# Routing logits of the experts in plain fp32, from an fp32 copy of the turned rows

**Profile.** One profiled execution on the slowest core, in us unless ns is written; L12 is line 12 of the kernel. 1 busy time (PEld: TensorE's weight loads), 2 busy tenths in 40 slices (PEclk: granted clock), 3 DMA queues, 4 the chain that ended last, 5 costly groups with the idle time before them and its releaser, 6 DMA issues.

```text
span 1147.9 us, 22452 instructions
## 1 busy us (share of the span) xinstructions
PE 1094.6 (95%) x7000; PEld 960.5 (84%) x7000; DVE 856.0 (75%) x2566; ACT 696.2 (61%) x1303; POOL 752.8 (66%) x811
## 2 busy tenths in 40 slices
PE   4899999999999999999999889999799999999997
PEld 3699999998999999999998778887678788877875
DVE  3788878877788878877877677776377777777776
ACT  3566666666666666766665555555466666666654
POOL 5778877877788778777876424552166566656665
PEclk9999999999999999999999899999899999999999
DMA  8400000010000000000000112111033334343432
GB/s 237 116 1 1 1 29 2 1 29 3 1 2 28 2 1 28 3 1 2 1 1 1 29 28 56 28 49 34 22 116 114 120 110 130 114 119 105 130 117 74
DMA packets 44186, 57.05 MB, mean 50 GB/s; under 512 B 6888, under 2 KB 20656, under 8 KB 44080
## 3 DMA queue, kind: packets, MB, share of 16 engines
q1 hardware_dynamic: 44080, 55.74, 16.2%
HBM read 46.80 MB, written 2.62 MB: 43 GB/s over the span
## 4 chain that ended last, share of the span: by engine, by line
PE 89%; DVE 4%; ACT 2%; POOL 2%; issue 2%; DMA 1%; SPq 0%; POOLq 0%; DVEq 0%; ACTq 0%
PE bank L1618 15%; PE bank L1787 15%; PE bank L1620 15%; PE bank L1619 15%; PE bank L1613 5%; PE bank L1774 4%; PE bank L1843 4%; PE bank L1760 4%; PE bank L1808 2%; PE bank L1752 2%; PE bank L1833 1%; PE bank L1829 1%; PE bank L1689 1%; POOL gated L885 1%; PE bank L1657 1%
## 5 line engine op out<-in xcount | busy, mean ns | idle before, releaser
L885 POOL TENSOR_TENSOR gated<-silu,spread 128x512 f32<-128x512 f32 x128 | 165.3, 1294 | 121.1 <-ACT silu L1148 105.1
L742 POOL TENSOR_TENSOR y_lo<-y,y_hi 128x512 fp32r<-128x512 f32 x96 | 123.2, 1283 | 117.3 <-ACT y_hi L941 117.3
L1787 PE MATMUL bank<-w,hid 128*128 128x128 f32 x1536 | 186.8, 275 | 1.2 <-DVE hid L1209 0.6
L1787 PEld LDWEIGHTS bank<-w,hid 128*128 128x128 f32 x1536 | 178.9, 192 | 2.4 <-DVE hid L1209 1.2
L948 ACT ACTIVATE leaky<-bank 128x512 f32<-128x512 f32 x192 | 115.1, 599 | 97.1 <-PE bank L1620 90.1
L1524 DVE TENSOR_TENSOR eh_lo<-bank,eh_hi 128x512 fp32r<-128x512 f32 x136 | 93.5, 688 | 65.4 <-ACT eh_hi L1138 64.8
L1209 DVE TENSOR_TENSOR hid<-bank,leaky 128x512 f32<-128x512 f32 x192 | 130.0, 680 | 4.8 <-ACT leaky L948 4.1
L1138 ACT ACTIVATE eh_hi<-bank 128x512 fp32r<-128x512 f32 x136 | 81.4, 598 | 70.4 <-DVE bank L1569 68.3
L939 ACT ACTIVATE y<-bank,ln_cols 128x512 f32<-128x512 f32 x96 | 75.3, 785 | 77.3 <-PE bank L1613 75.9
L1618 PE MATMUL bank<-y_hi,w_hi 128*128 128x512 f32 x240 | 105.0, 437 | 8.4 <-POOL y_lo L742 5.0
L1148 ACT ACTIVATE silu<-bank 128x512 f32<-128x512 f32 x136 | 81.1, 596 | 41.1 <-PE bank L1620 39.0
(11 more groups left out here) (263 smaller groups left out, 3111.8 us busy)
## 6 DMA issues: line engine op xcount, KB each, us to landing
spread<-comb_rows SPq DMA_DIRECT2D x256, 128.0 KB, 2.9
q_stack<-qp_hi SPq DMA_DIRECT2D x64, 64.0 KB, 2.0
q_stack<-qp_lo SPq DMA_DIRECT2D x32, 64.0 KB, 2.0
out_x<-final SPq DMA_DIRECT2D x7, 256.0 KB, 2.9
w_in<-in_L_attn_w SPq DMA_DIRECT2D x6, 256.0 KB, 2.6
w<-in_L_attn_w SPq DMA_DIRECT2D x6, 256.0 KB, 3.5
X<-in_x SPq DMA_DIRECT2D x2, 256.0 KB, 3.4
ctx_rows<-in_ctx SPq DMA_DIRECT2D x1, 512.0 KB, 11.4
```

What stands on the lines that cost most here:

```text
L742: pool.tensor_tensor(lo[:], y[:], hi[:].bitcast(F32), ALU.subtract).then_inc(s_lo, 1)
L885: pool.tensor_tensor(gated[:, at, :], silu[:, at, :], spread[:, p % SPREADS, :], ALU.mult).then_inc(mx["gated"], 1)
L1787: ins = pe.matmul(res_ps[:, t, :], hid[:, c, t * P:(t + 1) * P], w_2[par(n3)][:, c, :], start=(c == 0), stop=(c == FC - 1))
```

**Old kernel.**

- time, median of 3 runs: 1149.29 us (1147.9 to 1150.81)
- the profiled execution's own time: 1150.16 us
- span in its profile: 1147.9 us
- mean granted PE clock: 0.99
- PE busy: 1094.6 us (95%)
- DVE busy: 856.0 us (75%)
- POOL busy: 752.8 us (66%)
- ACT busy: 696.2 us (61%)
- PE on the chain that ended last: 89%

**Reference program.**

```python
flat = hidden_states.reshape(-1, d)             # 4096 x 128
logits = flat @ gate_w.T                        # 4096 x 32
scores = jax.nn.sigmoid(logits)
topk_w, topk_i = _group_topk(scores)            # 4 of 8 groups, then 8 of 32 experts
topk_w = topk_w / jnp.clip(topk_w.sum(axis=-1, keepdims=True), 1e-12)
combine = jnp.zeros((T, E), flat.dtype).at[jnp.arange(T)[:, None], topk_i].add(topk_w)
def body(acc, expert):                          # every expert on every token
    wg, wu, wd, w = expert
    h = jax.nn.silu(flat @ wg.T) * (flat @ wu.T)
    return (acc + w[:, None] * (h @ wd.T), None)
...
out = out + shared
```

**Patch.** The routing weights are kept as fp32 and not as two parts. At block 5 ACT copies the turned rows to a new fp32 buffer `xb_t`, waits for its own copy, and makes the high part from it; DVE makes the low part from the copy too. The logits are one plain fp32 matmul for each of the four tiles, where they were three of parts, and they wait for the first copy. Two spacers keep the other buffers where they were.

```diff
-        gate_hi = sb("gate_hi", [P, EXPERTS], F32R)
-        gate_lo = sb("gate_lo", [P, EXPERTS], F32R)
+        gate_t = sb("gate_t", [P, EXPERTS])
+        sb("space5", [P, EXPERTS])
...
+        own("space6", [P, 3600])
+        xb_t = own("xb_t", [P, GTOK])
...
-        turn_jobs += [([(gate_rows[:], 0, EXPERTS)], [(gate_hi[:], gate_lo[:], 0, EXPERTS)])]
+        turn_jobs += [([(gate_rows[:], 0, EXPERTS)], [(gate_t[:], None, 0, EXPERTS)])]
...
             def expert_in_act(n, stage):
                 if stage == 0:
                     act.wait_ge(mx["t"], n.done())
-                    act.activation(xb_hi[n.slot(2)][:], misc_ps(n), ACT.Copy).then_inc(mx["xhi"], 1)
+                    act.activation(xb_t[:], misc_ps(n), ACT.Copy).then_inc(mx["xhi"], 1)
+                    act.wait_ge(mx["xhi"], n.done(2, 1))
+                    act.activation(xb_hi[n.slot(2)][:], xb_t[:], ACT.Copy).then_inc(mx["xhi"], 1)
...
             def rows_low(n):
 
-                dve.wait_ge(mx["xhi"], n.done())
-                dve.tensor_tensor(xb_lo[n.slot(2)][:], misc_ps(n), xb_hi[n.slot(2)][:].bitcast(F32), ALU.subtract).then_inc(mx["xbt"], 1)
+                dve.wait_ge(mx["xhi"], n.done(2))
+                dve.tensor_tensor(xb_lo[n.slot(2)][:], xb_t[:], xb_hi[n.slot(2)][:].bitcast(F32), ALU.subtract).then_inc(mx["xbt"], 1)
...
             def expert_in(n, stage):
-                hi, lo = xb_hi[n.slot(2)], xb_lo[n.slot(2)]
...
                 elif stage == 1:
-                    pe.wait_ge(mx["xbt"], n.done())
+                    pe.wait_ge(mx["xhi"], n.done(2, 1))
                     for t in range(GT):
-                        rows = slice(t * P, (t + 1) * P)
-                        ins = parts(logit_ps(n)[:, t, :], hi[:, rows], lo[:, rows], gate_hi[:], gate_lo[:], True, True)
+                        ins = pe.matmul(logit_ps(n)[:, t, :], xb_t[:, t * P:(t + 1) * P], gate_t[:], start=True, stop=True)
                     ins.then_inc(mx["logit"], 1)
```

**Effect.** The kernel needs nearly the same time, 0.26% more.

The change took 1152.61 us (median of 8 runs, 1150.11 to 1153.52) against 1148.92 us before (8 runs, 1147.58 to 1150.81). The ratio, taken over all of these runs and not from the two medians (they alone would give 1.0032), is 1.0026, with a 95% interval of 1.0015 to 1.0038: 3.0 us slower, between 1.7 and 4.4.

What follows compares the result with a forecast made beforehand. PE was taken to bound nearly every expert-stage block, except just behind the logits, where a chain through ACT does. 6 x 0.3 + 0.6 - 0.4 = 2.0 us more gave 1151.3 us; predicted 1151.0, range 1147.5 to 1153.5 (8 in 10).

Steps and rivals of the forecast that it cites:

- The direction: Whole kernel: 2.0 us more; slower by over 0.3% had a chance of 0.18, faster by over 0.3% 0.10.
- the mechanism: Behind the logits, a chain through ACT's table loads sets PE's wait at block 10; ACT's extra 0.60 us copy delays it.
- the saving on PE is lost in the wait: Logits and block 10: PE arrives 0.4 us earlier, the product does not, so the wait grows by what the logits save.
- POOL, busy with the power operation of a norm, hides half of the copy: Silu of block 6: POOL is busy until 962.58, so 0.3 us passes on in six groups, 0.6 in one without that operation.
- the first group, prepared in the cross attention, keeps the 0.4 us saved on PE: Logits of the group prepared in the cross attention: only there may PE's saving of 0.4 us stay.
- The path to the other side: ACT's slack before the table load absorbs the copy and PE's 3.3 us saving is kept: 1146.0 us.
- the sum: Whole kernel: 6 x 0.3 + 0.6 - 0.4 = 2.0 us more, 1151.3 us.
- all of PE's 8.4 us of waits come from the chain behind the logits: Expert stage: PE's 28 waits for DVE's product come to 8.4 us, about 1.2 us for each of seven groups.

**Why the prediction was right.**

The prediction said 1151.0 us (1147.5 to 1153.5) and a change within 0.3%, with a chance of 0.72; the change measured 3.0 us slower by its ratio (1.7 to 4.4), 1152.61 us. The direction, the range and the mechanism held. That the change stays within 0.3% held narrowly: it measured 0.26%, with an interval up to 0.38%.

- The main cause: ACT copies the turned rows once more, 0.63 us, ahead of silu of block 6. From there the delay goes through POOL's scaling, DVE's product and ACT's high part of it to the first of two table loads, through the sigmoid to silu of block 8, and so to the up product of block 10, which PE must wait for. With this copy alone added, and the logits as they were, the kernel took 1.0026 times the time before (1.0014 to 1.0038), the same as with the whole change; with the splits into parts moved on to block 14 and the logits in plain fp32 it took 1.0006 times (0.9994 to 1.0019).
- That the saving on PE is lost in the wait: right. The logits went from 1.26 to 0.81 us (0.85 was forecast), PE arrived earlier and waited more. With a third of the short matmuls left out and nothing else changed, the block that holds them got shorter by 0.44 us in the fourth group, the block with the wait longer by 0.48, and the expert stage stayed at 311.5 us.
- That POOL, busy with the power operation of a norm, hides half of the copy, so that 0.3 us of delay is left in six groups, and 0.6 in the first, which has no such operation: right in four of the six and in the first. From the turned rows to the table load it was 4.99 to 5.02 us before and 5.28 to 5.31 after in the last four of these groups; in the first 5.57 and 6.15. In the second and third group that delay was larger, 4.80 us before and 5.21 to 5.22 after, but there PE had not waited at block 10 at all (2.09 to 2.10 us), so that some of it met slack: these groups grew by 0.33 and 0.31 us, near the forecast for another reason.
- The groups as a whole grew by 0.29 to 0.35 us in five of the six and by 0.55 in the first. The fifth grew by 0.58 where 0.3 was forecast: its block 13 took 2.83 us and not 2.51, and did so in all runs that had the extra copy at block 5 (2.81 to 2.83). In these three runs, and in none of the other five, DVE stood still for 0.21 us there and waited for nothing that the profile shows, just ahead of the product that PE waits for:

```profile
1018.26 0.69 DVE L1528 TENSOR_TENSOR eh_lo<-bank,eh_hi 128x512 fp32r<-128x512 f32 x1 [0.21 <-issue]
1018.87 0.69 DVE L1573 TENSOR_TENSOR bank<-gated,bank 128x512 f32<-128x512 f32 x1
```

  Why DVE stands still there is open.
- That the first group, prepared in the cross attention, keeps the 0.4 us saved on PE: about right, 0.30 us from its turned rows to the first gate product (25.75 to 25.45 us). The expert stage grew by 2.77 us, so that the profiles give 2.77 - 0.30 = 2.5 us in all, against 2.0 forecast. The rest of the difference between the two profiled spans (3.9 us) lies ahead of this: with the change the cross attention's first matmuls came 2.6 us later (637.99 against 635.41 us) and its first step was 1.3 us shorter (30.20 against 31.50). Two kernels whose program is the same as the change's up to there had 635.12 and 30.22 us (silu in place of the sigmoid) and 635.25 and 32.73 us (splits at block 14), so that this varies from profile to profile. That it is no part of the effect is likely, not shown.
- The path to the other side, 1146.0 us with the copy absorbed by slack on ACT and PE's saving kept: the copy's 0.63 us was absorbed only in part, in the fourth group 0.29 us of it reached the table load. When the loads are taken out of both kernels, with silu in place of the sigmoid (which gives other scores), it does come about: the change is then 2.9 us faster, 1144.47 against 1147.36 us.
- One reading did not hold, though no term of the sum hung on it: that all of PE's 8.4 us of waits come from the chain behind the logits, 1.2 us in each of seven groups. In the second and third group they came to 0.5 us each, all of it at blocks 12 and 13. Without the table loads 4.0 us of the idle time went, and only 2.0 us of time: the waits at blocks 12 and 13 stayed, and the ones that went had been noted ahead of a weight load, where 0.35 us of idle time had lengthened the block by 0.17 us. An expectation of 6 to 8.4 us built on that sum missed for these two reasons.

The trace of the change also bears on a price in the Trainium skill. Each table load took 1.28 us, and the next instruction of ACT followed within 0.02 us. "ScalarE: Activation LUTs", section "What ACT_TABLE_LOAD costs", gives about 1283 ns for the load, which agrees, and about 1380 ns of drain on top for every switch, which these rows do not show: load, sigmoid, load and the start of silu lie within 2.88 us (965.31 to 968.19 before, 967.93 to 970.81 after). The measurement decides here: a switch cost this kernel 1.28 us of ACT's time.

**What to carry to other kernels.**

An engine that is 95% busy may still not be what a given block waits for: before work is taken off it, look for the next place where it waits for another engine, and at what that wait's chain begins with. If the chain does not pass through the work that is taken away, the saving turns into a longer wait, and what is added at the head of the chain is paid as far as nothing on the way hides it, here 0.3 to 0.6 us for an operation of 0.63 us in each of seven groups. Work that is needed only a group later belongs behind the wait, but not so late that the next group's start waits for it: with the splits at block 14 no loss against the kernel before could be measured, with them at block 15 it was 0.33%.

**What the runs showed of the hardware.**

- ACT's table load began 0.01 to 0.02 us after the operation ahead of it had ended, while PE was still working on the operand of the sigmoid (load at 965.31, PE's next product at 966.15 in the kernel before). It did not wait for that data: with eight short matmuls instead of twelve it stood 5.02 us behind the turned rows as before, and with the extra copy 5.31 us with eight or with twelve.
- Four plain fp32 matmuls of 32 columns left eight records and took 0.81 us; twelve matmuls of parts with as many columns took 1.26 us. Both are 0.10 to 0.11 us a record, and eight matmuls of parts shortened the block as much as the eight plain fp32 records did (2.90 us both, 3.34 with twelve). At this width the time went with the number of records, and plain fp32 was the cheaper form by a third.
- Idle time in a weight load's record was more than PE lost. 0.35 us of it lengthened the block by 0.17 us, 1.08 us by 0.92.
- ACT's copy of 128x512 took 0.60 us when it read the accumulator (`bank`), and 0.63 us when it read `xb_t`.
